# A straight run of 36 expert and shared tiles with paired scale chains, the last four shared tiles behind the expert tiles

**Profiler page.** One profiled execution on the slowest core, in us unless ns is written; L12 is line 12 of the kernel. 1 busy time (PEld: TensorE's weight loads), 2 busy tenths in 40 slices (PEclk: granted clock), 3 DMA queues, 4 the chain that ended last, 5 costly groups with the idle time before them and its releaser, 6 DMA issues.

```text
span 684.3 us, 11204 instructions
## 1 busy us (share of the span) xinstructions
PE 559.5 (82%) x3285; PEld 462.2 (68%) x3294; DVE 404.4 (59%) x796; ACT 308.7 (45%) x626; POOL 205.2 (30%) x417
## 2 busy tenths in 40 slices
PE   1898999987456646656537999999999999999996
PEld 1797979786323323333315889988898889988895
DVE  2687888855957654677734464456534654456325
ACT  2646565654035655777722343435235422425122
POOL 2404050504068768767736101400050001000000
PEclk9999999996855797698956999999999999989998
DMA  7643627251600001021163330321215022121000
GB/s 239 194 171 87 206 77 229 85 159 46 192 12 20 9 0 32 24 98 63 69 219 123 114 123 1 83 103 63 93 40 128 17 77 77 38 85 61 32 1 32
DMA packets 28156, 60.23 MB, mean 88 GB/s; under 512 B 4627, under 2 KB 15253, under 8 KB 27989
## 3 DMA queue, kind: packets, MB, share of 16 engines
q1 hardware_dynamic: 25252, 52.07, 23.7%
q0 software_dynamic: 2176, 5.52, 3.2%
q10 hardware_dynamic: 688, 2.16, 0.9%
HBM read 53.96 MB, written 5.78 MB: 87 GB/s over the span
## 4 chain that ended last, share of the span: by engine, by line
PE 65%; POOL 13%; issue 8%; DVE 7%; ACT 3%; POOLq 1%; SPq 1%; DMA 1%; DVEq 0%; ACTq 0%
PE bank L755 20%; PE bank L729 13%; PE bank L561 8%; PE bank L736 6%; PE bank L533 6%; POOL xg L1789 3%; POOL mst L1836 3%; POOL mst L1832 2%; POOL mst L1834 1%; PE bank L782 1%; PE bank L765 1%; PE bank L506 1%; SPq L323 1%; PE bank L725 1%; PE bank L483 1%
## 5 line engine op out<-in xcount | busy, mean ns | idle before, releaser
L1605 DVE SCALAR_TENSOR_TENSOR ring_lo<-bank,ring_hi 128x512 fp32r<-128x512 f32 (+1 forms) x128 | 71.1, 556 | 114.5 <-ACT ring_hi L1116 114.4
L1116 ACT ACTIVATE ring_hi<-bank 128x512 fp32r<-128x512 f32 (+1 forms) x128 | 62.9, 492 | 149.1 <-PE bank L729 79.1
L755 PE MATMUL bank<-ring_hi,sw 128*128 128x512 f32 x256 | 91.9, 400 | 0.3 <-issue 0.3
L729 PE MATMUL bank<-x_hi,sw 128*128 128x512 f32 x240 | 87.8, 410 | 0.0
L755 PEld LDWEIGHTS bank<-ring_hi,sw 128*128 128x128 f32 x256 | 49.4, 193 | 12.5 <-issue 1.1
L1859 POOL TENSOR_TENSOR xs<-gat,bias_b 128x1024 f32<-128x1024 f32 (+1 forms) x4 | 9.6, 2394 | 158.4 <-DVE gat L1487 158.4
L729 PEld LDWEIGHTS bank<-x_hi,sw 128*128 128x128 f32 x240 | 47.0, 196 | 11.0
L1447 DVE SCALAR_TENSOR_TENSOR hf<-bank,mst,g_sb 128x512 f32<-128x512 f32 x36 | 27.0, 751 | 45.6 <-ACT g_sb L1032 45.6
L1552 DVE TENSOR_TENSOR tw_lo<-raw,tw_hi 128x1024 fp32r<-128x1024 f32 x32 | 39.1, 1223 | 21.7 <-ACT tw_hi L1093 21.7
L755 PE MATMUL bank<-ring_lo,sw 128*128 128x512 f32 x128 | 51.4, 401 | 0.0
L729 PE MATMUL bank<-x_lo,sw 128*128 128x512 f32 x120 | 48.9, 407 | 0.0
(11 more groups left out here) (285 smaller groups left out, 1508.3 us busy)
## 6 DMA issues: line engine op xcount, KB each, us to landing
raw<-in_wi SPq DMA_DIRECT2D x16, 512.0 KB, 3.6
raw<-in_wo SPq DMA_DIRECT2D x16, 512.0 KB, 4.2
w_raw<-in_gT SPq DMA_DIRECT2D x10, 512.0 KB, 4.5
w_odd<-in_gT SPq DMA_DIRECT2D x8, 512.0 KB, 4.7
raw<-in_sw SPq DMA_DIRECT2D x8, 512.0 KB, 3.9
b_raw<-in_b SPq DMA_DIRECT2D x7, 384.0 KB, 3.8
w_raw<-in_dT SPq DMA_DIRECT2D x5, 512.0 KB, 3.6
y_d<-ys SPq DMA_DIRECT2D x20, 128.0 KB, 1.7
```

The lines of the kernel that those rows point to most:

```text
L729: last = mm(out[:, :], w[:, k, fs], x[:, k, :], start=m == 0, stop=m == len(seq) - 1)
L755: last = mm(out, w[:, f, ms], x[:, columns(st)], start=opens and t == 0, stop=f == KF - 1 and t == 2, skip_group_check=True)
L1116: fn(ring[st % 3][0][:, c], bank[HB[st % 3]][:, c], ACT.Relu).then_inc(q.h4h, 1)
L1605: stt(lo[:, c], bank[HB[st % 3]][:, c], 0.0, hi[:, c].bitcast(F32), ALU.max, ALU.subtract).then_inc(q.h4l, 1)
```

**Old kernel.**

| | before |
|---|---|
| median of 3 runs | 678.15 us |
| the profiled execution | 686.0 us |
| its span | 684.3 us |
| its mean granted TensorE clock | 0.897 |
| busy PE / DVE / ACT / POOL | 559.5 / 404.4 / 308.7 / 205.2 us |

**Computes.**

```python
def bitlinear(x, w):
    xn = rmsnorm(x, 1e-8)
    xq = activation_quant(xn)     # scale = 127 / clip(max|xn|, 1e-5); clip(round(xn * scale), -128, 127) / scale
    wq = weight_quant(w)          # round(w / mean|w|) clipped to -1, 0, 1, times mean|w|
    return xq @ wq.T

def bit_mlp(x, gate_proj_w, down_proj_w):          # 256 -> 2 * 512 -> 256
    gate, y = jnp.split(bitlinear(x, gate_proj_w), 2, axis=-1)
    return bitlinear(jax.nn.silu(gate) * y, down_proj_w)

shared_out = bit_mlp(x_flat, shared_gate_w, shared_down_w)     # all 2048 rows: 16 tiles of 128
for e in range(8):                                             # at most 320 rows each: 20 tiles of 128
    keep = sel[e] & (cumsum(sel[e]) <= 320)
    routed = routed + where(keep, w_e, 0)[:, None] * bit_mlp(x_flat, expert_gate_w[e], expert_down_w[e])
return routed + shared_out
```

**Change tried.** The tiles of the stage become one straight list (SEQ) without hardware loops: 12 shared tiles, 20 expert tiles, 4 shared tiles. POOL works out the scales for two tiles at once, and the scales of the input rows for many tiles at once. DVE scales and rounds the hidden rows in one pass, the rounding constant stays in them, PE turns them in fp32, and ACT takes the constant off while it copies them out of PSUM. Every second expert result is evicted by ACT. Several tiles get one buffer more (q_t 3, g_sb 2, h_t 2, hf 6). The gathers of the expert rows stand in front of the scale chains in another grouping. All pieces of sw but the last two are split within the expert tiles, the last two while the shared tiles at the end run. The last stage's gather buffers (gat, nets, ring) lie at the start of the area of the expert weights, its own weights (tw) behind them, and their first write waits for the last tile.

```diff
-    r2b = Area(r2_at)
-    tw1, tw2 = [], []
...
-    r4 = Area(r2b.at)
+    r4 = Area(r2_at)
     gat = r4.put("gat", [P, 2 * TP, D], F32)
...
+    tw1, tw2 = [], []
+    for n in range(2):
+        tw1.append([r4.put(f"tw1_{q}{n}", [P, KD, F], F32R) for q in ("hi", "lo")])
...
+    LATE = NT - TP
+    SEQ = [("shared", t) for t in range(LATE)] + [("expert", t) for t in range(ST)] + [("shared", t) for t in range(LATE, NT)]
+    G = len(SEQ)
+    AT = {tile: g for g, tile in enumerate(SEQ)}
+    PIECES = {AT["expert", 2 * n + 7]: n for n in range(6)}
+    PIECES.update({AT["expert", ST - 1] + 7 + n: 6 + n for n in range(2)})
+    GATHERS = (5, 3, 2, 2, 2, 1, 1, 1, 1, 2)
+    SCALES = {3: 0, 5: 1, 8: 2, 11: 3}
+    LAST_Y = AT["expert", ST - 1] + 1
...
# PE
+        def turn_hidden(g):
+            pe.wait_ge(q.hr, g + 1)
+            need(pe, q.h_tc, g)
+            for k in range(KI):
+                last = nc.tensor.transpose(bank[HT][:, k * P:(k + 1) * P], hf[:, g % NB, k * P:(k + 1) * P], id_f[:, :])
+            last.then_inc(q.h_tp, 1)
...
+        turn_rows(0)
+        turn_rows(1)
+        for g in range(G + 6):
+            if 1 <= g < G - 1:
+                turn_rows(g + 1)
+            if g < G:
+                gate_up(g)
+            if 0 <= g - 5 < G:
+                turn_hidden(g - 5)
+            if 0 <= g - 6 < G:
+                mlp_down(g - 6)
...
# ACT
-                fn(hf[:, jj, :], hf[:, jj, :], ACT.Identity, scale=mst[:, jj, 6:7], bias=RND).then_inc(q.hq1, 1)
...
+                fn(h_t[:, g % 2, :, :].rearrange("p k c -> p (k c)"), bank[HT][:, :], ACT.Identity, bias=MRND).then_inc(q.h_tc, 1)
...
+        for g in range(G + 6):
+            if g < G:
+                silu(g)
+            if g in PIECES:
+                if PIECES[g] == 6:
+                    for k in range(TE):
+                        act.wait_ge(y_out[k], 16 * (E // 2))
+                s_high(PIECES[g] // 2, PIECES[g] % 2)
+            if 0 <= g - 1 < G:
+                square(g - 1)
+            if 0 <= g - 6 < G and on_act(g - 6):
+                out_of(g - 6)
+            if 0 <= g - 5 < G:
+                hidden_turned(g - 5)
...
             if c == 0:
+                act.wait_ge(q.y_ok, G)
                 need(act, q.l2d, SP * p)
...
# DVE
-                ts(hq[:, jj, :], hf[:, jj, :], ROUND, None, ALU.subtract).then_inc(q.hq2, 1)
...
+        def hidden_round(g):
+            v.wait_ge(q.mch, 8 * (g // 2) + 7)
+            ts(hf[:, g % NB, :], hf[:, g % NB, :], mst[:, 7, g % NB:g % NB + 1], ROUND, ALU.mult, ALU.add).then_inc(q.hr, 1)
...
+        rows_turned(0)
+        rows_turned(1)
+        for g in range(G + 6):
+            if 4 <= g < 4 + WC:
+                w_tern(E, 0, g - 4)
+            if g + 2 < G:
+                rows_turned(g + 2)
+            if 0 <= g - 6 < G and not on_act(g - 6):
+                out_of(g - 6)
+            if g < G:
+                hidden(g)
+            if 0 <= g - 3 < G:
+                hidden_round(g - 3)
+            if g in PIECES:
+                s_low(PIECES[g] // 2, PIECES[g] % 2)
...
# POOL
+        def hidden_scales(k):
+            g, n = 2 * k, 8 * k
...
+            hold(q.hsq, g + 2)
+            hold(q.hmax, g + 2)
+            ts(var, ssq, 1.0 / I, 1e-8, ALU.mult, ALU.add).then_inc(q.mch, 1)
+            hold(q.mch, n + 1)
+            tt(r, var, MHALF.broadcast_to([P, 2]), ALU.pow).then_inc(q.mch, 1)
...
+            tt(od, m, by, ALU.mult).then_inc(q.mch, 1)
...
+        for k in range(G // 2):
+            if k < len(GATHERS):
+                gather(sum(GATHERS[:k]), GATHERS[k])
+            if k in SCALES:
+                tile_scales(SCALES[k])
+            hidden_scales(k)
...
-        hold(q.y_ok, NT + ST)
+        hold(q.y_ok, LAST_Y)
         for k in range(TE):
-            hold(y_out[k], 16 * (E // 2) + 1)
+            hold(y_out[k], 16 * (E // 2))
         gather_rows(0)
```

More of the change, by code:

```diff
@@ L47 @@
 DUMP = NS
+NB = 6
 def need(eng, sem, value):
@@ L87, in _program @@
     m_lo = keep.put("m_lo", [P, KD, D], F32R)
-    consts = keep.put("consts", [P, 4], F32)
-    MHALF, MONE, I127, RND = (consts[:, k:k + 1] for k in range(4))
+    consts = keep.put("consts", [P, 5], F32)
+    MHALF, MONE, I127, RND, MRND = (consts[:, k:k + 1] for k in range(5))
     r1 = Area(keep.at)
@@ L113, in _program @@
     assert s_a.at <= r2_at + 5 * per
-    r2b = Area(r2_at)
-    tw1, tw2 = [], []
-    for n in range(2):
-        tw1.append([r2b.put(f"tw1_{q}{n}", [P, KD, F], F32R) for q in ("hi", "lo")])
-        tw2.append([r2b.put(f"tw2_{q}{n}", [P, KF, D], F32R) for q in ("hi", "lo")])
     r3 = Area(r2.at)
@@ L167, in _program @@
     oh_c = rr.put("oh_c", [P, 2, NT, ST], F16)
-    inv = rr.put("inv", [P, ST], U32)
     fr = rr.put("fr", [P, KD, D], F32)
@@ L179, in _program @@
     r3 = Area(r3_at)
-    q_t = r3.put("q_t", [P, 2, KD, P], BF16)
+    q_t = r3.put("q_t", [P, 3, KD, P], BF16)
     q_ta = r3.put("q_ta", [P, KD, P], BF16)
     q_tb = r3.put("q_tb", [P, KD, P], BF16)
[L183 to L186, removed]
+    g_sb = r3.put("g_sb", [P, 2, I], F32)
+    hf = r3.put("hf", [P, NB, I], F32)
+    h_t = r3.put("h_t", [P, 2, KI, P], BF16)
     h_ta = r3.put("h_ta", [P, KI, P], BF16)
     h_tb = r3.put("h_tb", [P, KI, P], BF16)
-    mst = r3.put("mst", [P, TE, 12], F32)
+    mst = r3.put("mst", [P, 10, NB], F32)
     m_junk = r3.put("m_junk", [P, I], BF16)
+    inv = r3.put("inv", [P, ST], U32)
+    ms_s = r3.put("ms_s", [P, NT], F32)
+    ms_e = r3.put("ms_e", [P, ST], F32)
     top = Area(nc.sbuf_usable_end // 32 * 32 - 2 * 4096)
@@ L213, in _program @@
     gl = r4.put("gl", [P, 8, 2, 3], F32)
+    tw1, tw2 = [], []
+    for n in range(2):
+        tw1.append([r4.put(f"tw1_{q}{n}", [P, KD, F], F32R) for q in ("hi", "lo")])
+        tw2.append([r4.put(f"tw2_{q}{n}", [P, KF, D], F32R) for q in ("hi", "lo")])
     assert r4.at <= top.at
@@ L231, in _program @@
         route r_sub r_exp cnt_rd r_ps r_inv oh_ok oh_used built2 tsc rows_ok q_tp q_tc gu msg silu hmul hsq hmax
-        mch hq1 hq2 h_tp h_tc dn y_ok s_hi s_lo gix comb xb rows_in xt_ps x4h x4l hp inv_ok h4h h4l l2d ne_a
+        mch hr h_tp h_tc dn y_ok s_hi s_lo gix comb xb rows_in xt_ps x4h x4l hp inv_ok h4h h4l l2d ne_a
         ne_d thi tsp g1_ps gh_ok gt_ok g2_ps gch gexp e_g1 e_hid e_g2 e_gl e_exp e_mix e_rs e_zh e_zl e_f e_o pool_held sync_held zh zl f_ps f_ok o_out g1_in""".split()
@@ L268, in _program, with is_split, on_act, last_split @@
     UP = 2 * R + D
[L271 to L295, removed]
+    LATE = NT - TP
[7 more added lines that the diff above has]
+    LAST_Y = AT["expert", ST - 1] + 1
+    def is_split(g):
+        kind, t = SEQ[g]
+        return kind == "expert" and t % TE == MID
+    def on_act(g):
+        kind, t = SEQ[g]
+        return kind == "expert" and t % 2 == 1
+    def last_split(g):
+        return max(n for n in range(g) if is_split(n))
     def flat(ap):
@@ L407, in s_load, with y_store @@
             sp.dma_start(raw[k][:, :], a["sw"][ds(m, 1), k].rearrange("a p f -> (a p) f")).then_inc(s_in[k], 16)
[L409 to L412, removed]
+        def y_store(t):
+            sp.wait_ge(q.y_ok, AT["expert", t] + 1)
+            sp.dma_start(y_d[P * t:P * (t + 1), :], ys[:, t % TE, :]).then_inc(y_out[t % TE], 16)
         sp.wait_ge(q.lg_sb, NT)
@@ L416, in _ @@
         s_load(0, 1)
[L417 to L426, removed]
+        for t in range(ST):
+            y_store(t)
+            for n in range(6):
+                if t == 2 * n + 1:
+                    s_load(n // 2 + 1, n % 2)
         sp.dma_start(g1_sb[:, :, :], a["g1"]).then_inc(q.g1_in, 16)
@@ L631, in _ @@
         last.then_inc(q.oh_used, 1)
-        def rows_of(kind, i, j, c):
-            if kind == "shared":
[L636 to L678, removed]
-                for n, (m, w, k) in enumerate(seq):
[L680 to L690, removed]
@@ new lines, in rows_of, with weights, turn_rows @@
+        def rows_of(g, k):
+            kind, t = SEQ[g]
+            return (q_all if kind == "shared" else xg)[:, t, k * P:(k + 1) * P]
+        def weights(g):
+            kind, t = SEQ[g]
+            if kind == "shared":
+                return [(None, wq_s)]
+            e = 2 * (t // TE)
+            if t % TE == MID:
+                return [(0, wq[:, e, :]), (1, wq[:, e + 1, :])]
+            return [(None, wq[:, e + (1 if t % TE > MID else 0), :])]
+        def turn_rows(g):
+            kind, t = SEQ[g]
+            need(pe, q.q_tc, g)
+            if kind == "expert" and t % TE == 0:
+                pe.wait_ge(g_in[t // TE], 16 * TE)
+            for k in range(KD):
+                last = nc.tensor.transpose(bank_b[QT][:, k * P:(k + 1) * P], rows_of(g, k), id_b[:, :])
+            last.then_inc(q.q_tp, 1)
@@ new lines, in gate_up @@
+        def gate_up(g):
+            pe.wait_ge(q.q_tc, g + 1)
+            if SEQ[g] == ("expert", 0):
+                pe.wait_ge(q.w_out, WC * (E + 1))
```

(212 more changed lines are left out.)

45 lines of the change are left out of this document (removed).

**Outcome.** Change in run time: -8.6%.

The kernel after takes 621.55 us (median of 4 runs, 621.33 to 622.16), the kernel before 680.21 us (median of 4, 675.73 to 684.53). The ratio is 0.914, with a 95% interval of 0.9074 to 0.9205: 58.7 us less.

The account below looks back on a forecast made before the run. It took the 36-tile stage to be bound by a chain of waits through POOL's small operations and issue, with DVE setting the pace afterwards: 678 - 36 + 5 - 11 = 636 us, range 618 to 656 us.

Parts of the forecast that it names:

- No engine is full: In the stage of 36 small tiles, PE was busy 13.31 of 20 us, DVE 14.93, ACT 15.85, POOL 14.40.
- the chain's price for a tile about halves: On POOL in the tile stage, working out two tiles' scales in one chain about halves its price per tile.
- DVE sets the pace, 2.9 us a tile in place of 3.93: In the tile stage, DVE should set the pace: 36 tiles take 105 us in place of 141, 36 us less.
- ACT loses a pass of 0.80 us: In the tile stage, ACT's scaling pass of 0.80 us goes, as DVE scales and rounds in its existing pass.
- 5 us given back for the gathers in front of the first chain: Five gathers of 1.02 us now stand before the first scale chain, so 5 us are added back.
- The store and the gathers overlap with the late tiles, 16.5 us become 5: Behind the stage, four late shared tiles overlap store and gathers; 16.5 us shrink to about 5, 11 us less.
- The other side, TensorE at its lower clock through the stage: Strongest contrary case: lower clock plus fp32 turns make the stage 173 us and the time about 690 us.
- The fp32 turns: In the tile stage, turning hidden rows as fp32 costs PE more, but PE has room.
- the 4.8 us for a tile: In the contrary case, PE needs 4.8 us for every tile of the stage, making it 173 us.

**Why the prediction was right in direction and short in size.**

The prediction was 636 us, and 621.55 us were measured, inside the range of 618 to 656 us. It forecast 42 us less than the 678 us of before, and 58.7 us less than the kernel before were measured.

**The main cause: one-tile scale chains on POOL had set the pace, and pairing the tiles freed it.** With the chains put back to one tile, and all else as in the kernel after, the kernel took 664.02 us, so 42.5 of the 58.7 us hang on the pairing. DVE then stood idle for 35.5 us ahead of its rounding, waiting for POOL (200 to 320 us), where it is 4.2 us with paired chains (200 to 300 us). From the other end, with only the two powers of the chain made cheap in the kernel before, it fell by 23.5 us to 658.94 us. The rest was smaller: with all shared tiles in front again the kernel took 629.94 us (8.4 us), and with the rounding pass back on ACT, in the better of the two places tried there, 627.56 us (6.0 us). The three sum to 56.9 us, though each was undone alone and nothing shows that they add. The straight order without loops and the added buffers were not undone alone; but with one-tile chains the straight kernel, late tiles included, is only 18.4 us faster than the kernel before on that chip. Something of the loops can be read off POOL: the chain of before, six operations for a tile, took 2.4 to 2.6 us for most tiles that ran straight and about 2.9 us or more inside the loops, with gaps of 0.2 us between operations in place of 0.1 us.

**"No engine is full" misread POOL.** The prediction took POOL's 14.40 of 20 us as room, though it saw that the chain of waits ran through POOL's operations. In the kernel before, 230 to 340 us, POOL's groups add up to 81.0 us of work and 30.6 us of idle time, which is the whole stretch, a group cut by its edge being counted whole. What POOL waited for there:

```profile
POOL mst L1839 <- POOL mst L1836: 6.5, 21, 0.4
POOL mst L1834 <- POOL mst L1832: 5.2, 23, 0.5
POOL mst L1832 <- POOL mst L1830: 4.4, 23, 0.2
POOL mst L1836 <- POOL mst L1834: 4.2, 23, 0.2
POOL xg L1789 <- issue: 3.1, 10, 0.6
POOL mst L1821 <- issue: 1.8, 7, 0.4
POOL mst L1839 <- ACT hf L1036: 0.4, 1, 0.4
POOL mst L1830 <- ACT m_junk L1042: 0.3, 1, 0.3
```

The releaser of 20.3 us of it is POOL's own last operation, 4.9 us are its own issue, and other engines account for 0.7 us. A chain of dependent small operations filled POOL here at a busy share of about 73%. The step that the prediction built on this, that the chain's price for a tile about halves, was right: the median chain took 2.94 us for one tile before and 3.25 us for two tiles after, and 2.97 us for one tile with the pairing undone. The Trainium skill's page "GPSIMD Engine Reference", section "Elementwise — side-by-side cycle accounting", counts a dispatch for every instruction on top of its elements; the traces agree for a multiplication, whose second column is nearly free (0.19 us on 128x1 and mostly 0.19 to 0.20 us on 128x2), and less so for a power, 0.56 us on 128x1 and 0.70 us or more on 128x2.

**"DVE sets the pace, 2.9 us a tile in place of 3.93": right for the second half of the stage, both sizes off.** It is the mis-sized term, 36 us forecast, 31 us with the gathers, and 49.2 us measured. Between the first and the 36th product, a step took 4.08 us before and 2.67 us after. The 3.93 us came from a stretch that holds 28 of the tiles but only 10 of the 20 gathers. The 2.9 us came from one slice in which DVE had more to do than on average: over the whole stage before (194 to 350 us) DVE was busy 98.7 us, that is 2.74 us for each of 36 tiles, and the change took 10 evictions of 0.48 us off it. That DVE sets the pace holds from about 250 us on: from there to 275 us the chain of waits runs mostly through DVE, DVE is busy 19.16 of 20 us (260 to 280 us), and POOL waits 11.8 us for ACT's squares (250 to 291 us). Up to there POOL was still full, which the prediction did not see. All that it waited for in 190 to 250 us of the kernel after:

```profile
POOL xg L1790 <- issue: 4.7, 17, 0.7
POOL xg L1790 <- DVE mst L1445: 0.5, 3, 0.2
```

The chain of waits there runs mostly through POOL's gathers and scale chains. With the 10 evictions given back to DVE, all of them in the second half, the kernel took 624.24 us; these 2.7 us fit DVE as the limit there, but the medians of the kernel before differ by 4 us from one measurement to another.

**"ACT loses a pass of 0.80 us": true, but worth little by itself.** With the pass back on ACT the kernel took 627.56 us if it stands behind the squares, and 652.86 us if it stands ahead of them. Ahead of them, ACT waited 23.0 us for POOL's scales and POOL 39.5 us for ACT's squares. I had expected ACT's load to cost 20 us in either place; what cost more was the order of ACT's queue.

**"5 us given back for the gathers in front of the first chain": no net loss.** The three steps from the fourth to the seventh tile's product took 13.6 us (197.88 to 211.52), about 6 us over the later pace. But the kernel before paid for its gathers as well, with steps of 4.5 to 5.9 us between 201.96 and 227.35. To the 12th product it was 44.4 us before and 30.6 us after.

**"The store and the gathers overlap with the late tiles, 16.5 us become 5": wrong mechanism, near size.** The stretch stayed at 17.2 us, since the gathers wait for the last expert tile's store, and combining, turning and the first matmul wait for the gathers; nothing in the late tiles shortens that path. Their splitting of the last pieces of sw may even have drawn it out: one gather took 1.89 us (296.33 to 298.22) beside such a pass on DVE, where most take 0.95 us, and with all shared tiles in front the stretch is 16.1 us. The 11 us forecast came out as 8.4 us by luck, because the four tiles fill the drain of the pipeline: from the 36th product to the last expert eviction it was 11.2 us before and 4.4 us after, and 12.1 us with all shared tiles in front.

**The other side, TensorE at its lower clock through the stage, did not come.** The granted clock was 0.91 to 1.00 between 200 and 280 us after, that is at or near the 2.4 GHz level, where it had been 0.51 to 0.93 between 200 and 340 us before; PE had become busier, 15.5 to 16.2 of 20 us between 240 and 280 us. The fp32 turns did cost more: four took 0.63 us, and four bf16 turns 0.39 us with the rounding back on ACT. But PE was not what the stage waited for, and its clock was not what had held the stage back: POOL waited for other engines for 0.7 us of 110 us before, and with one-tile chains in the kernel after for none between 230 and 285 us, also where the granted clock was 1.00 (260 to 280 us). No run shows the 4.8 us for a tile, and the rival's own sum does not come out: 678 - 141 + 173 + 5 - 11 is 704 us, not 690.

**What to carry to other kernels.**

An engine that runs a chain of dependent small operations can be full well below a busy share of 100%. Add its idle time that its own last operation ended to its busy time before saying that it has room, and work out several tiles in one operation where the price is that of the instruction. When a pass moves to another engine, look at what stands behind it in that engine's queue: a pass that waits for a result should not stand ahead of the work that the next such result needs. Independent tiles behind the last dependent ones hide the drain of a pipeline, not the store and the gathers that follow it.

**What was not expected of the hardware.**

- POOL's small operations took longer beside one pass of DVE. In the kernel with one-tile chains six powers took 1.43 us in place of 0.57 us, each beside DVE's split of a piece of sw (fp32, 128x1024, 1.22 us), ending 0.42 to 0.43 us after it. In the kernel before, six operations of the chain that take 0.18 to 0.27 us took 1.00 to 1.30 us beside the same pass. No run moved the split, so that it holds POOL up is read from these coincidences alone.
- A copy of 128x512 out of PSUM on ACT took 0.57 us from bf16 and 0.68 us from fp32 with a bias.
- An indirect DMA mostly costs POOL about 0.95 us to issue (up to 1.2 us for the first of a run) and 0.30 us of issue time to the next, in the stage and in front of the last stage alike: eight of them are 10 us that stand between the last expert store and the last stage.
